# Sums of the key and query weights by accumulating DMA, eight weight slots, a new order, and the softmax division on VectorE

## The chip, the cores and the metric

The kernel runs on all eight cores of one Trainium2 chip. Each core takes two of the 16 batch entries and works alone: there is no exchange between cores. The metric is the time of one execution on the device in microseconds, that of the slowest core. The engines of a core are named TensorE (PE in the profile; PEld its weight loads), VectorE (DVE), ScalarE (ACT), GpSimd (POOL) and SyncE (SP, which only issues transfers here).

## The reference

A tower of three blocks, in float32:

```
h = gelu(groupnorm(conv7(x)))            # x 64 x 2048 per entry, 128 channels out
h = conv1x1(depthwise5(h, stride 2) + b) # 128 x 1024
h = gelu(groupnorm(h))
n = layernorm(h)                         # over the 1024 features of each of 128 tokens
q, k, v = n @ Wq, n @ Wk, n @ Wv         # 16 heads of 64
q, k = rotary(q), rotary(k)
h = h + (softmax(causal(q k^T) / 8) v) @ Wo
n = layernorm(h)
gate = top 16 of 64 experts, softmax of their scores
h = h + 2 * ((n @ A^T) * gate) @ B^T     # A 512 x 1024, B 1024 x 512
```

Four square matrices of 1024 x 1024 and A and B, 20 MB in all, are read by every core.

## The kernel before, in words

Every product is made of three products of 16-bit halves: an operand is split into a high part (ScalarE's copy to float16) and a low part (VectorE subtracts the high part from the scaled original, `low`, line 1241), and high x high, high x low and low x high are added in PSUM. The scale that a float16 high part needs is a power of two taken from the sum of the squares of the weight matrix: ScalarE squares a piece (`square`, line 496), TensorE adds the partitions up (`total`, line 916), and VectorE makes the scale in some eight small operations (`kq_scale`, `one_scale`).

The weights come in 20 pieces of 128 x 2048 numbers (1 MB): 0 to 3 are V's, 4 to 11 those of K and Q in turn (two of them for each four heads), 12 to 15 the output projection's, 16 to 19 A and B. SyncE loads them in order into six slots `raw0` to `raw5`, piece p into slot p mod 6; a load waits until the piece that was there is done with (`load_piece`, line 363). The rotary embedding is built into K and Q: from each pair of neighbouring weight columns the kernel needs the sum and the difference. GpSimd forms them (`plus_or_minus`, line 421: two operations a piece) in two extra tiles `plus_minus`, and K/Q's high and low parts are taken from these.

The stages follow one another: convolution of both entries with first norm and gelu; depthwise products; second norm, gelu, layer norm; transposes and V; then the attention, a loop of eight steps j of two heads for both entries; then the output projection, second layer norm, the experts. The order on each engine is written out by hand and is fixed; semaphores tie the engines together. One step of the attention:

- TensorE: three quarters of the K/Q projection of step j+1, the scores of step j, the last quarter; transposes of the probabilities of j-1; their product with V for j-2. Totals of squares stand in between: that of pieces 10 and 11 ahead of the scores of step 1, that of the output weights at the end of step 4.
- VectorE: row maxima (`maxima`, line 1341), half a piece of low parts, rotation of step j+1 (`rotate`), the reciprocal of the row sums (`invert`), low parts of K/Q (`qk_part`), of the probabilities (`pt_part`) and of the attention's output (`o_part`), another half piece.
- ScalarE: four exponentials (`exps`), high parts, one high part of a weight piece, one square.
- GpSimd: probabilities times the reciprocal (`divide`, line 449), and sums.

The output projection's parts (`project_out`, line 898) wait for `ow_low`, the number of output pieces whose low part is there: (last + 1) // 2 for the head pairs up to `last`. Two parts of it stand ahead of the scores of step 7.

## Time and profile before

| | |
|---|---|
| median of 2 runs | 216.94 us (216.01 to 217.86) |
| the profiled execution | 217.0 us; span of its slowest core 215.2 us |
| busy, share of the span | TensorE 86%, VectorE 77%, ScalarE 61%, GpSimd 26% |
| chain that ended last | VectorE 40%, TensorE 17%, issue 17%, ScalarE 12%, GpSimd 5%, DMA 4% |
| moved by DMA | 25.46 MB, 118 GB/s over the span |

The span runs from the first to the last instruction of the core; the execution's time has 1.8 us more. A busy share is an average over stages with different limits. The chain is followed back from the last instruction, at each step to what released it; "issue" is time in which the engine waited for nothing that the profile shows.

### The profile page before, as it was taken

Reading aid. Unit: us, or ns where it says so; the run is one execution under the profiler, and the core shown is the slowest. Engines: PE = TensorE matmul, PEld = TensorE weight load, DVE = VectorE, ACT = ScalarE, POOL = GpSimd, SP = SyncE. Lnnn points to the kernel's source line nnn. Section 1 sums busy time; section 2 is a strip of 40 time slices with the busy share of each in tenths; the row PEclk is TensorE's granted clock in tenths of the full one; section 3 lists DMA queues with packets and bytes.
Section 4 is the critical chain, followed back from the end, with each engine's and each line's share of the span. In section 5 each row is a group of like instructions: output and inputs, shape, how many; then the busy total and the mean of one; then the engine's idle time right before and its main releaser. Section 6 shows DMA issues by size and latency. Waiting matters only on the chain.

```text
span 215.2 us, 3224 instructions; the slowest of 8 cores (210.9 to 215.2 us)
## 1 busy us (share of the span) xinstructions
PE 185.3 (86%) x1214; PEld 121.1 (56%) x1214; DVE 166.2 (77%) x295; ACT 130.6 (61%) x189; POOL 55.8 (26%) x48
## 2 busy tenths in 40 slices
PE   7889499958599969997689698799969899999993
PEld 2566378836454434486468486688825344545441
DVE  0667666676795897989998898889988868978952
ACT  3362682190475859839866949899986439526200
POOL 1009100435534101761644918101110101010000
PEclk9999669999859979999889879999999999999999
DMA  5999994000005749774142350500064000000022
GB/s 149 202 219 337 362 332 169 0 2 0 0 3 184 235 174 283 295 221 172 24 174 62 132 199 2 195 3 0 5 215 175 0 3 0 3 0 2 0 101 97
DMA packets 5056, 25.46 MB, mean 118 GB/s; under 512 B 800, under 2 KB 928, under 8 KB 2480
## 3 DMA queue, kind: packets, MB, share of 16 engines
q1 hardware_dynamic: 5040, 25.24, 36.4%
q8 instruction: 10, 0.16, 0.3%
q14 instruction: 6, 0.05, 0.1%
HBM read 24.19 MB, written 1.05 MB: 117 GB/s over the span
## 4 chain that ended last, share of the span: by engine, by line
DVE 40%; PE 17%; issue 17%; ACT 12%; POOL 5%; DMA 4%; SPq 3%; POOLq 0%; DVEq 0%; ACTq 0%
DVE kq L1242 9%; DVE vo_lo L1242 5%; ACT prob L593 5%; DMA xs<-x 4%; PE banks L728 3%; DVE qk_lo L1116 3%; POOL rstd L446 3%; ACT kq L488 3%; PE banks L824 2%; DVE mx L1343 2%; SPq L361 2%; PE banks L816 2%; PE banks L817 2%; DVE exp_i L1219 2%; DVE xn L1210 2%
## 5 line engine op out<-in xcount | busy, mean ns | idle before, releaser
L728 PE MATMUL banks<-xt_hi,kq 128*128 128x256 f16 x256 | 46.6, 282 | 0.0
L505 ACT ACTIVATE square_out<-raw 128x2048 bf16<-128x2048 f32 x20 | 38.1, 1907 | 4.3 <-DMA raw<-w_all 3.8
L433 POOL TENSOR_TENSOR plus_minus<-raw 128x1024 f32<-128x1024 f32 x16 | 32.0, 2008 | 29.0 <-DVE kq L1242 29.0
L728 PE MATMUL banks<-xt_lo,kq 128*128 128x256 f16 x128 | 36.0, 282 | 0.0
L1242 DVE SCALAR_TENSOR_TENSOR kq<-plus_minus,scl,kq 128x1024 f16<-128x1024 f32 x16 | 26.7, 1686 | 3.5 <-ACT kq L488 3.4
L728 PEld LDWEIGHTS banks<-xt_hi,kq 128*128 128x128 f16 x256 | 26.0, 101 | 4.6 <-issue 0.2
L446 POOL TENSOR_TENSOR rstd<-var,half_neg 128x1 f32<-128x1 f32 x8 | 6.4, 806 | 54.4 <-DVE var L1194 29.1
L593 ACT ACTIVATE prob<-banks,nb,unscale 128x128 f32<-128x128 f32 x32 | 14.2, 455 | 10.2 <-DVE nb L1346 10.2
L488 ACT ACTIVATE kq<-plus_minus,scl 128x2048 f16<-128x2048 f32 x8 | 15.9, 1998 | 6.9 <-DVEq L1275 6.9
L1242 DVE SCALAR_TENSOR_TENSOR vo_lo<-raw,scl,vo_hi 128x1024 f16<-128x1024 f32 (+1 forms) x12 | 19.5, 1631 | 0.0
L755 PE MATMUL banks<-split,cwh_dup 128*128 128x512 f32 x56 | 16.0, 429 | 1.8 <-issue 0.9
L454 POOL TENSOR_TENSOR pn<-prob,rinv 128x512 f32<-128x512 f32 x8 | 9.6, 1195 | 30.4 <-DVE rinv L1353 30.4
L488 ACT ACTIVATE vo_hi<-raw,scl 128x2048 f16<-128x2048 f32 x8 | 15.9, 2001 | 0.0
L755 PEld LDWEIGHTS banks<-split,cwh_dup 128*128 128x128 f32 x56 | 11.3, 206 | 5.4 <-issue 1.9
L728 PEld LDWEIGHTS banks<-xt_lo,kq 128*128 128x128 f16 x128 | 12.9, 101 | 1.7
L728 PE MATMUL banks<-vo_hi,o_hi 128*128 128x512 f16 x32 | 12.1, 380 | 1.5 <-DVE vo_lo L1242 1.5
L816 PE MATMUL banks<-vo_hi,xt_hi 128*128 128x512 f16 x32 | 12.7, 398 | 0.0
L817 PE MATMUL banks<-vo_hi,xt_lo 128*128 128x512 f16 x32 | 12.6, 395 | 0.0
L728 PE MATMUL banks<-vo_hi,o_lo 128*128 128x512 f16 x32 | 12.1, 379 | 0.0
L728 PE MATMUL banks<-vo_lo,o_hi 128*128 128x512 f16 x32 | 12.1, 379 | 0.0
L1116 DVE TENSOR_TENSOR qk_lo<-qk,qk_hi 128x512 f16<-128x512 f32 x8 | 9.7, 1217 | 2.9 <-ACT qk_hi L488 2.9
L488 ACT ACTIVATE kq<-raw,scl 128x2048 f16<-128x2048 f32 x4 | 7.9, 1996 | 5.6 <-DVEq L1292 5.6
(170 smaller groups left out, 390.5 us busy)
## 6 DMA issues: line engine op xcount, KB each, us to landing
raw<-w_all SPq DMA_DIRECT2D x20, 1024.0 KB, 6.1
out<-plus_minus SPq DMA_DIRECT2D x4, 256.0 KB, 2.2
xs<-x SPq DMA_DIRECT2D x2, 252.8 KB, 6.9
xs<-x SPq DMA_DIRECT2D x2, 252.5 KB, 8.2
xn<-token_w SPq DMA_DIRECT2D x1, 448.0 KB, 4.4
xs<-x SPq DMA_DIRECT2D x1, 259.5 KB, 7.8
xs<-x SPq DMA_DIRECT2D x1, 259.2 KB, 7.0
xn<-token_w SPq DMA_DIRECT2D x1, 256.0 KB, 5.3
```

The costliest lines, as they stand in the source:

```text
L433: pool.tensor_tensor(out=dst[:, :, s, :], in0=src[:, :, :, 0], in1=src[:, :, :, 1], op=(ALU.add, ALU.subtract)[s]).then_inc(sums_made, 1)
L446: pool.tensor_tensor(out=rstd[:, i:i + 1], in0=var[:, i:i + 1], in1=half_neg[:, :], op=ALU.pow).then_inc(root_made, 1)
L454: pool.tensor_tensor(out=pn[:, :, :], in0=prob[:, :, :], in1=rinv[:, :].unsqueeze(2).to_broadcast([P, NH, P]), op=ALU.mult).then_inc(divid ...
L488: return act.activation(dst, src, ACT.Copy, **kw)
L505: act.activation(square_out[:, :], raw[piece % RING][:, :], ACT.Square, accum_out=sq[:, sq_col(piece):sq_col(piece) + 1]).then_inc(squared, 1)
L593: act.activation(prob[:, c, :], s_ps[:, hh, b * P:(b + 1) * P], ACT.Exp, bias=nb[:, c:c + 1], scale=u_exp[j // 2], accum_out=rsum[:, c:c + ...
L728: last = pe.matmul(o, l, r, start=first, stop=end)
L755: pe.matmul(dst, cwh_dup[:, k * H:(k + 1) * H], split[b][:, t0 + k:t0 + k + BLK], start=(k == 0), stop=False)
L816: pe.matmul(dst, xt_hi[:, k, tokens], vo_hi[:, c:c + BLK], start=k == 0, stop=False)
L817: pe.matmul(dst, xt_lo[:, k, tokens], vo_hi[:, c:c + BLK], start=False, stop=False)
L1116: return dve.tensor_tensor(out=dst, in0=src, in1=hi, op=ALU.subtract)
L1242: return dve.scalar_tensor_tensor(out=dst, in0=src, scalar=scl[:, scale_col:scale_col + 1], in1=hi, op0=ALU.mult, op1=ALU.subtract)
```

## The change

- **Sums by DMA.** The K and Q pieces are laid out in memory with their even columns first and their odd ones behind. When a piece is squared, its odd half is negated in place (pieces 4 to 6 by ScalarE, 7 to 11 by VectorE), and GpSimd issues two DMAs of 512 KB, which add the other half from memory to each half: even + odd and even - odd. GpSimd's elementwise sums and the tiles `plus_minus` are gone. ScalarE and VectorE take their parts from the slot itself.
- **Eight slots.** Two more slots lie where the convolution's tiles were; the first loads into them wait for the depthwise products. A K/Q slot is free when the low part is made.
- **Order.** VectorE takes both elementwise operations that GpSimd had for the second entry (the input's low part and the second half of the gelu's). The m_lo products, casts, V's high and low products, totals and many squares change places; the warm-up matmuls ahead of V go from eight to three.
- **Division.** VectorE divides behind its reciprocal (`divide`), ahead of `qk_part`.

```diff
-RING = 6
+RING = 8
...
 def load_piece(p):
     last = p - RING
+    if last == -2:
+        sp.wait_ge(dw_done, 2 * B)
     if last in V_PIECES:
         sp.wait_ge(vw_low, last + 1)
     elif last in KQ_PIECES:
-        sp.wait_ge(squared, last + 1)
-        sp.wait_ge(sums_made, 2 * (last - KQ_PIECES[0] + 1))
-    elif last in O_PIECES:
-        sp.wait_ge(ow_low, last - O_PIECES[0] + 1)
+        sp.wait_ge(kq_low, last - KQ_PIECES[0] + 1)
...                                                # GpSimd
+            def add_other_half(i):
+                piece = KQ_PIECES[i]
+                pool.wait_ge(negated, i + 1)
+                slot, half = raw[piece % RING], PIECE // 2
+                pool.dma_start(slot[:, 0:half], w_all[piece][:, half:PIECE],
+                               accum_op=ALU.add).then_inc(sums_in[i], 16)
+                pool.dma_start(slot[:, half:PIECE], w_all[piece][:, 0:half],
+                               accum_op=ALU.add).then_inc(sums_in[i], 16)
...
             roots(0, 2)
-            ...                                    # all sums, late g, divide(j)
+            add_other_half(0)
+            roots(2, 6)
+            for i in range(1, 2 * NKQ):
+                add_other_half(i)
             roots(6, 8)
...                                                # ScalarE
             def kq_weight(n, which):
                 act.wait_ge(kq_scaled, n + 1)
-                act.wait_ge(sums_made, 2 * (2 * n + which + 1))
+                act.wait_ge(sums_in[2 * n + which], 32)
...
-                copy(kq_part(n, which, 0), pm[which][:, :], scale=scl[:, col:col + 1]).then_inc(kq_high, 1)
+                copy(by_group(kq_part(n, which, 0)), kq_sums(n, which),
+                     scale=scl[:, col:col + 1]).then_inc(kq_high, 1)
...                                                # TensorE, start
-            depthwise(0, 0, lambda: average(0, 1, stat1, stat1_made))
             total(v_total, V_PIECES, v_totalled)
+            depthwise(0, 0, lambda: average(0, 1, stat1, stat1_made), cut=2)
...
-            keep_warm(bank(6), 8)
-            project_v(0, 0, early=lambda: average(1, 1, stat2, stat2_made))
...
+            keep_warm(bank(6), 3)
+            project_v_high(0, 0)
+            project_v_high(0, 1)
+            total(kq_total[0], KQ_PIECES[0:2], kq_totalled)
+            project_v_low(0, 0)
+            transpose_xn(1)
+            project_v_low(0, 1)
+            project_v_high(1, 0)
+            project_v_low(1, 0)
...                                                # VectorE
+            def negate(i):
+                piece = KQ_PIECES[i]
+                dve.wait_ge(squared, piece + 1)
+                odd = raw[piece % RING][:, PIECE // 2:PIECE]
+                dve.tensor_scalar(out=odd, in0=odd, scalar1=-1.0, scalar2=None, op0=ALU.mult).then_inc(negated, 1)
...
-            def invert(j):
+            def divide(j):
                 dve.wait_ge(exp_made, (j + 1) * NH)
+                chain.link(dve.reciprocal(rinv[:, :], rsum[:, :]))
                 if j > 0:
-                    dve.wait_ge(divided, j)
-                dve.reciprocal(rinv[:, :], rsum[:, :]).then_inc(inverted, 1)
+                    dve.wait_ge(pt_made, j)
+                dve.tensor_tensor(out=pn[:, :, :], in0=prob[:, :, :],
+                                  in1=rinv[:, :].unsqueeze(2).to_broadcast([P, NH, P]),
+                                  op=ALU.mult).then_inc(divided, 1)
```

**ScalarE at the first step of the attention.** `raw4` and `raw5` are pieces 10 and 11 before; in the change these are `raw2` and `raw3`. `prob` is the four exponentials of a step. Before:

```order
L488 ACTIVATE qk_hi0<-qk32 128x512
L505 ACTIVATE square_out,sq<-raw4 128x2048
L505 ACTIVATE square_out,sq<-raw5 128x2048
L593 ACTIVATE prob,rsum<-banks,nb,unscale 128x128 x4
L488 ACTIVATE qk_hi1<-qk32 128x512
L488 ACTIVATE kq0<-plus_minus0,scl 128x2048
L505 ACTIVATE square_out,sq<-raw0 128x2048
L593 ACTIVATE prob,rsum<-banks,nb,unscale 128x128 x4
L488 ACTIVATE qk_hi0<-qk32 128x512
```

With the change:

```order
L446 ACTIVATE qk_hi0<-qk32 128x512
L446 ACTIVATE kq1<-raw7,scl 128x2048
L563 ACTIVATE prob,rsum<-banks,nb,unscale 128x128 x4
L446 ACTIVATE qk_hi1<-qk32 128x512
L446 ACTIVATE kq0<-raw0,scl 128x2048
L463 ACTIVATE square_out,sq<-raw2 128x2048
L463 ACTIVATE square_out,sq<-raw3 128x2048
L563 ACTIVATE prob,rsum<-banks,nb,unscale 128x128 x4
```

The two squares have moved from ahead of the first exponentials to the end of the step, behind the copy of piece 8 (`kq0<-...`), and the square of piece 12 is gone from it.

**ScalarE at steps 3 and 4.** Before, where `raw3` is piece 15 and `raw4` piece 16:

```order
L488 ACTIVATE kq1<-plus_minus1,scl 128x2048
L505 ACTIVATE square_out,sq<-raw3 128x2048
L593 ACTIVATE prob,rsum<-banks,nb,unscale 128x128 x4
L488 ACTIVATE qk_hi1<-qk32 128x512
L488 ACTIVATE pt_hi1<-banks 128x512
L488 ACTIVATE o_hi<-banks 128x256
L505 ACTIVATE square_out,sq<-raw4 128x2048
L488 ACTIVATE vo_hi<-raw0,scl 128x2048
L593 ACTIVATE prob,rsum<-banks,nb,unscale 128x128 x4
L488 ACTIVATE qk_hi0<-qk32 128x512
```

With the change, where `raw6` is piece 14, `raw7` piece 15 and `raw0` piece 16:

```order
L463 ACTIVATE square_out,sq<-raw6 128x2048
L563 ACTIVATE prob,rsum<-banks,nb,unscale 128x128 x4
L446 ACTIVATE qk_hi1<-qk32 128x512
L446 ACTIVATE pt_hi1<-banks 128x512
L446 ACTIVATE o_hi<-banks 128x256
L463 ACTIVATE square_out,sq<-raw7 128x2048
L463 ACTIVATE square_out,sq<-raw0 128x2048
L563 ACTIVATE prob,rsum<-banks,nb,unscale 128x128 x4
L446 ACTIVATE qk_hi0<-qk32 128x512
L446 ACTIVATE pt_hi0<-banks 128x512
L446 ACTIVATE o_hi<-banks 128x256
L446 ACTIVATE vo_hi<-raw4,scl 128x2048
```

The square of piece 15 has moved from step 3 behind the copies of step 4, and the first copy of an output piece (`vo_hi<-raw0`) from step 4 to step 5.

**VectorE at steps 5 and 6.** `mx` are the row maxima of the next step, `vo_lo` half a piece of the output projection's low parts. Before, from the end of step 5, where `raw0` to `raw2` are pieces 12 to 14:

```order
L1116 TENSOR_TENSOR o_lo<-banks,o_hi 128x256
L1242 SCALAR_TENSOR_TENSOR vo_lo<-raw0,scl,vo_hi 128x1024
L1242 SCALAR_TENSOR_TENSOR vo_lo<-raw1,scl,vo_hi 128x1024
L1343 TENSOR_REDUCE mx<-banks 128x4
L1346 TENSOR_SCALAR nb<-mx,unscale 128x4
L1242 SCALAR_TENSOR_TENSOR vo_lo<-raw1,scl,vo_hi 128x1024
L1332 TENSOR_TENSOR qk32<-banks,cst 128x512
L1353 RECIPROCAL rinv<-rsum 128x4
L1116 TENSOR_TENSOR qk_lo1<-qk32,qk_hi1 128x512
L1116 TENSOR_TENSOR pt_lo1<-banks,pt_hi1 128x512
L1116 TENSOR_TENSOR o_lo<-banks,o_hi 128x256
L1242 SCALAR_TENSOR_TENSOR vo_lo<-raw2,scl,vo_hi 128x1024
```

With the change, from the end of step 5, where `raw4` and `raw5` are pieces 12 and 13:

```order
L1214 SCALAR_TENSOR_TENSOR vo_lo<-raw4,scl,vo_hi 128x1024
L1320 TENSOR_REDUCE mx<-banks 128x4
L1323 TENSOR_SCALAR nb<-mx,unscale 128x4
L1309 TENSOR_TENSOR qk32<-banks,cst 128x512
L1328 RECIPROCAL rinv<-rsum 128x4
L1331 TENSOR_TENSOR pn<-prob,rinv 128x512
L1088 TENSOR_TENSOR qk_lo1<-qk32,qk_hi1 128x512
L1088 TENSOR_TENSOR pt_lo1<-banks,pt_hi1 128x512
L1088 TENSOR_TENSOR o_lo<-banks,o_hi 128x256
L1214 SCALAR_TENSOR_TENSOR vo_lo<-raw4,scl,vo_hi 128x1024
L1214 SCALAR_TENSOR_TENSOR vo_lo<-raw5,scl,vo_hi 128x1024 x2
L1320 TENSOR_REDUCE mx<-banks 128x4
```

By the maxima of step 6 one half is done where it was three, and by those of step 7 four where it was five; the last three of these now stand right ahead of the maxima.

## Rows read from the trace of the kernel before

**Rows 1.** The head of the page.
```profile
span 215.2 us, 3224 instructions; the slowest of 8 cores (210.9 to 215.2 us)
```

**Rows 2.** Costliest groups (page), and groups by form, VectorE: busy us, mean ns.
```profile
L433 POOL TENSOR_TENSOR plus_minus<-raw 128x1024 f32<-128x1024 f32 x16 | 32.0, 2008 | 29.0 <-DVE kq L1242 29.0
...
L1242 DVE SCALAR_TENSOR_TENSOR kq<-plus_minus,scl,kq 128x1024 f16<-128x1024 f32 x16 | 26.7, 1686 | 3.5 <-ACT kq L488 3.4
L1151 DVE TENSOR_TENSOR gscale<-rstd,prm 128x1 f32<-128x1 f32 x4 | 4.0, 1001 | 2.4 <-POOL rstd L446 2.4
L1219 DVE TENSOR_SCALAR exp_i<-exp_t 128x2 int32<-128x2 int32 x4 | 4.0, 992 | 0.1
L1131 DVE TENSOR_TENSOR moments<-moments,b 128x1 f32<-128x1 f32 x2 | 2.2, 1110 | 0.1
L1142 DVE TENSOR_TENSOR var<-banks,neg_mean 128x1 f32<-128x1 f32 x4 | 0.6, 158 | 0.1
L1210 DVE TENSOR_SCALAR xn<-h_res,ln_mv,rstd 128x1024 f32<-128x1024 f32 x4 | 4.8, 1202 | 2.7 <-POOL rstd L446 2.7
```

**Rows 3.** Timeline, VectorE: start us, duration us, line, what.
```profile
75.08 0.81 DVE L1210 TENSOR_SCALAR xn<-h_res,ln_mv,rstd 128x1024 f32<-128x1024 f32 x1 [0.66 <-POOL rstd L446]
107.60 1.28 DVE L1242 SCALAR_TENSOR_TENSOR kq<-plus_minus,scl,kq 128x1024 f16<-128x1024 f32 x1
112.10 0.66 DVE L1116 TENSOR_TENSOR qk_lo<-qk,qk_hi 128x512 f16<-128x512 f32 x1
```

**Rows 4.** Timeline, TensorE: start us, duration us, line, what, idle before.
```profile
24.50 0.56 PE L769 MATMUL banks<-moments,cst 128*128 128x3 f32 x2 [2.97 <-DVE moments L1132]
61.10 3.62 PE L928 MATMUL banks<-v_hi 128*128 128x512 f16 x8
142.52 0.39 PE L923 MATMUL banks<-sq,cst 128*128 128x4 f32 x2
146.69 0.38 PE L864 MATMUL banks<-mask_bf,ident_bf 128*128 128x256 bf16 x2
159.07 0.38 PE L728 MATMUL banks<-vo_hi,o_hi 128*128 128x512 f16 x1 [0.84 <-DVE vo_lo L1242]
160.14 0.38 PE L728 MATMUL banks<-vo_hi,o_lo 128*128 128x512 f16 x1
```

**Rows 5.** Timeline, ScalarE.
```profile
31.59 1.92 ACT L505 ACTIVATE square_out<-raw 128x2048 bf16<-128x2048 f32 x1 [0.58 <-DMA raw<-w_all]
140.47 1.91 ACT L505 ACTIVATE square_out<-raw 128x2048 bf16<-128x2048 f32 x1
145.86 1.91 ACT L505 ACTIVATE square_out<-raw 128x2048 bf16<-128x2048 f32 x1
```

**Rows 6.** Busy time by stretch, 24 to 30 us: then granted clock, DMA share, GB/s.
```profile
24.00:30.00 6.00, 5.50 (x14) 4.47 (x15) 3.83 (x10) 4.83 (x5) 0.56 (x1) 0.50 1.00 325
```

**Rows 7.** Timeline, VectorE in the attention: row maxima of steps 0, 1, 4 to 7, two others.
```profile
106.75 0.68 DVE L1343 TENSOR_REDUCE mx<-banks 128x4 f32<-128x512 f32 x1
116.51 0.68 DVE L1343 TENSOR_REDUCE mx<-banks 128x4 f32<-128x512 f32 x1
141.81 0.68 DVE L1343 TENSOR_REDUCE mx<-banks 128x4 f32<-128x512 f32 x1
148.82 0.68 DVE L1343 TENSOR_REDUCE mx<-banks 128x4 f32<-128x512 f32 x1
154.07 0.41 DVE L1116 TENSOR_TENSOR o_lo<-banks,o_hi 128x256 f16<-128x256 f32 x1
156.79 0.68 DVE L1343 TENSOR_REDUCE mx<-banks 128x4 f32<-128x512 f32 x1
163.56 0.68 DVE L1343 TENSOR_REDUCE mx<-banks 128x4 f32<-128x512 f32 x1
173.62 0.75 DVE L1368 SCALAR_TENSOR_TENSOR h_res<-banks,unscale,h_res 128x512 f32<-128x512 f32 x1 [1.93 <-PE banks L728]
```

**Rows 8.** DMA issues (page): KB each, median us from issue to landing.
```profile
raw<-w_all SPq DMA_DIRECT2D x20, 1024.0 KB, 6.1
```

More of the change, by code:

```diff
@@ L290, in audio_tower_kernel @@
     vw_low = sem("vw_low")
-    sums_made = sem("sums_made")
+    negated = sem("negated")
+    sums_in = [sem(f"sums_in{i}") for i in range(2 * NKQ)]
     kq_high = sem("kq_high")
@@ L801, in transpose_xn, with project_v_high @@
                     last.then_inc(xt_ps_made, 1)
-            def project_v(b, f, early=None, late=None):
+            def project_v_high(b, f, between=None):
                 pe.wait_ge(xt_low, 2 * (b + 1))
@@ L809, in project_v @@
                 for k in range(KC):
-                    if k == 4 and early:
-                        early()
+                    if k == 4 and between:
+                        between()
                     if b == 0 and k % 4 == 0:
@@ L1249, in v_scale, with v_weight @@
                 dve.sem_inc(v_scaled, 1)
-            def v_weight(i):
+            def v_weight(i, halves=(0, 1)):
                 dve.wait_ge(vw_high, i + 1)
-                c = slice(i * PIECE, (i + 1) * PIECE)
-                low(vo_lo[:, c], raw[V_PIECES[i] % RING][:, :], V_, vo_hi[:, c]).then_inc(vw_low, 1)
+                c = slice(halves[0] * PIECE // 2, (halves[-1] + 1) * PIECE // 2)
+                at = slice(i * PIECE + c.start, i * PIECE + c.stop)
+                done = low(vo_lo[:, at], raw[V_PIECES[i] % RING][:, c], V_, vo_hi[:, at])
+                if 1 in halves:
+                    done.then_inc(vw_low, 1)
             def router_norm():
@@ L1279, in kq_weight @@
                 for half in halves:
-                    c = slice(half * PIECE // 2, (half + 1) * PIECE // 2)
-                    done = low(kq_part(n, which, 1)[:, c], pm[which][:, c], KQ_ + 2 * n + which,
-                               kq_part(n, which, 0)[:, c])
+                    done = low(by_group(kq_part(n, which, 1))[:, :, half], kq_sums(n, which)[:, :, half],
+                               KQ_ + 2 * n + which, by_group(kq_part(n, which, 0))[:, :, half])
                 if 1 in halves:
@@ L1390, in _, with split_second_x @@
             split_x(2)
[L1391 to L1396 removed]
+            def split_second_x(i):
+                c0, c1 = max(XCUT[1][i], 1), XCUT[1][i + 1]
+                dve.wait_ge(x_in[1][i], 32)
+                dve.tensor_copy(split[1][0:CIN, XCUT[1][i]:c1], xs[1][0:CIN, XCUT[1][i]:c1])
+                dve.wait_ge(pair_made, len(x_in[0]) + i + 1)
+                subtract(split[1][CIN:P, c0:c1], xs[1][CIN:P, c0 - 1:c1 - 1],
+                         pair[1][CIN:P, c0 - 1:c1 - 1].bitcast(F32)).then_inc(x_split, 1)
+            conv_stats(0, 0)
+            split_second_x(0)
             conv_stats(0, 1)
@@ L1456, in _ @@
                 maxima(j)
[L1457 removed]
+                if j < 5:
                     weight_half(3 + j, 1)
```

256 lines of the change are left out of this document (108 added, 148 removed).

## The prediction

> **What bounds the kernel now.** I read the head of the page and the groups first, then the timelines of the engines around every place where an engine sat idle. The profiled span is 215.2 us [rows 1] and its run took 217.0 us, within 0.1 us of the median of 216.94; the sum below is made against 217.0, so 1.8 us lie outside the span and stay. The reader should see in the groups that VectorE is slow beside GpSimd: a half piece of K/Q low parts takes 1.28 us when it is alone, while its group of 16 has a mean of 1.686 and GpSimd's 16 sums take 2.0 us each [rows 2, 3]. A one-column operation takes 0.158 us, but gscale has a mean of 1.001, exp_i 0.992 and the shifted moments 1.110 [rows 2]. So up to the attention VectorE holds everybody up. In the attention the step is a ring: row maxima on VectorE, exponentials and copies on ScalarE, projections and scores on TensorE. Its period is 7.0 us from step 4 to 5 and 6.8 from 6 to 7 [rows 7], and in the places where a total of squares stands in TensorE's queue the square is only just there: the one of piece 15 starts at 140.47 and the total of the output weights at 142.52 [rows 4, 5].
>
> **The start, up to row maxima 0 (106.75 [rows 7]).** All of this lies on the path, since each piece releases the next.
> - The first average waited 2.97 us for VectorE at 24.50 [rows 4]. The five m_lo products and two casts are moved behind it, the two batch-1 subtractions (1.2 each) are put before it; I count it at 21.7: +2.8. With the gap gone the 6 us at granted clock 0.50, the lower level of 1.2 GHz [rows 6], shrink: +2.4.
> - But the total of V's squares is now ahead of the depthwise products, and piece 3 lands only at 31.59 [rows 5]; its square ends at 33.65, the convolutions would end at 31.0. TensorE idles: -2.7. After a comparable gap of 2.97 the clock was low [rows 4, 6], so I charge the first six products half speed: -1.4. The average now stands after six products, not nine: +0.7. Second average so +1.8; the half-speed rest of the products: -2.2.
> - Contention that goes with GpSimd's elementwise work: gscale 4 x (1.001 - 0.158) = +3.4; moments 2 x 0.95, less its own 0.1, +1.7; one of the two slow exp_i, half of 4 x 0.83 = +1.7; the first of four xn, group 4.8 against 4 x 0.81, +1.5; the K/Q halves have 16 x 0.41 = 6.5 too much, but I count only one instance of 1.6, as the others lie beside V's projection [rows 2, 3].
> - Warm-up matmuls 8 to 3: eight took 3.62 [rows 4]; three at the upper level some 0.65: +3.0.
> - VectorE's three negations before the attention: the nearest row is xn, also one 1024-wide input with scalars, 0.81 [rows 3]; bounds 0.66 and 1.28 [rows 3]. 3 x 0.8 = -2.4. ScalarE's three lie in its idle time.
> - V's low parts still arrive one by one (some 2.5 us each, two halves of 1.28 [rows 3]), TensorE waits some 2.6 us for the last, and the clock falls again: -2.5.
>
> The late subtraction that GpSimd gave VectorE (1.2) is covered by TensorE's depthwise products; without that cover it would cost its 1.2. Sum: 1.8 - 2.2 + 3.4 + 1.7 + 1.7 + 1.5 + 1.6 + 3.0 - 2.4 - 2.5 = 7.6. V's products in the new order (all high ones first) save some wait that I put at 1: I take **8.5 us gained**. Bounds: 6 if the clock stays low longer; 13.7 if it never falls (4.7 back) and V's order gives 1.5.
>
> **The attention.** Times are from the row maxima of a step, t. The exponentials end at t+2.8. Moving the division to VectorE is nearly free: qk_lo alone takes 0.66 [rows 3] and ran at 1.3 beside GpSimd's division; now division 0.66 and qk_lo 0.66 follow one another, and VectorE is through with o_lo at 154.07 + 0.41 - 148.82 = t+5.66 as before [rows 7]. If the division were as slow as a contended one it would be 0.6 a step more. What costs is the order.
> - **Step 0.** The squares of pieces 10 and 11 are moved from ahead of the loop behind the copy of piece 8, and TensorE needs both before score 1. The copy starts at t+4.05 once the scale is there, ends at 6.0, two squares of 2.1 (1.91 and their read-out [rows 5]) end at 10.2, total and scores 1.1: t+11.3. Before: 116.51 - 106.75 = 9.76. **+1.5.**
> - **Steps 1 to 3.** Contended halves and exp_i go, two negations come: -0.5, -1.1, 0. **-1.6.**
> - **Step 4.** Piece 15's square now stands where piece 16's stood, 145.86, which is t+4.05 [rows 5, 7]. It ends at 6.15; the total follows; from the total to score 5 took 146.69 - 142.52 = 4.2 [rows 4]; with the scores and the wait 0.85: t+11.1, before 148.82 - 141.81 = 7.0. +4.1. TensorE idles nearly 4 us meanwhile, and at half speed for some 3 us loses another 1.6. **+5.7.**
> - **Step 5.** The scale of the output weights is computed behind o_lo (5.66, nine small operations, 1.1 to 6.8), ScalarE copies the first piece to 8.8, and VectorE's half piece of 1.28 stands before the next maxima: 10.0, before 156.79 - 148.82 = 8.0. **+2.0.**
> - **Step 6.** Behind o_lo three halves, to t+9.2. TensorE needs the second piece's before six products of the output projection (1.07 from the first to the sixth start, 1.45 with its end [rows 4]; before, the first waited 0.84 for the same thing), and the score is behind these: t+11.2, before 163.56 - 156.79 = 6.8. +4.4, clock +0.5. **+4.9.**
> - **Step 7.** Two more halves before pt_lo 7 (t+7.3, since the projection of head pair 4 needs piece 2, and the last transpose is behind it), two more before the last o_lo (t+13.4), then six and three products: first residual at t+15.1, before 173.62 - 163.56 = 10.1 [rows 7]. +5.0, clock +0.4. **+5.4.**
>
> Sum 1.5 - 1.6 + 5.7 + 2.0 + 4.9 + 5.4 = **17.9 us lost**, 15.4 of it if the clock never falls. Behind the first residual the two programs are alike.
>
> **The sums by DMA.** A piece's sum must land within about 8 us of its negation for piece 10, 15 for piece 11, 9.5 for piece 5, more for the others. No row shows such a DMA. Nearest is a plain load of the same 1 MB from HBM, 6.1 us to landing [rows 8]; two transfers whose destination is read as well are at most twice that, 12.2. I take the lower end, nearest in bytes from HBM: cost 0; cover is that slack. Only a page prices a DMA issued from GpSimd: by the Trainium skill's "DMA: Bandwidth & Descriptors", section on the anatomy of one DMA, about 2.0 us plus bytes over 436e3, thus an estimate of 3.2 us for a half and 6.4 for two in series, which leaves the sum as it is. The eight slots free the loads early, but after piece 5 no load is waited for before, so nothing is gained there: ScalarE's idle for a DMA at 31.59 is 0.58 [rows 5] and stays.
>
> 217.0 - 8.5 + 17.9 = 226.4, rounded to **226 us**.
>
> **The rivals.**
> - **A, the clock holds: not slower.** The mechanism is TensorE's granted clock in the new gaps, chiefly before the depthwise products and in step 4. If it stays at the upper level, 217.0 - 13.7 + 15.4 = 218.7. Against it: after 2.97 us of idle the stretch 24 to 30 ran at 0.50 [rows 4, 6]. For it: the warm-ups stay, and the gaps may be shorter than I place them. It decides where the start gains over about 11 us. 0.24.
> - **B, the sums are slow.** At 12.2 us each, in series, piece 10's sum comes 4 late and piece 11's 24.4 - 15.6 = 8.8; total 226.4 + 8.8 = 235. It decides from 8 us a piece. The Trainium skill's "DMA: Bandwidth & Descriptors", rules for kernel authors, says that an accumulating DMA reads its destination and writes it later; no run here shows what that costs. For it: doubled traffic. Against it: the DMA engines are idle through most of the attention. 0.09.
> - **C, faster.** If the loop's waits cost half (7.7), because work behind a late score is done when it comes, and the start gives 13.7: 211. In step 4 TensorE itself is the late one, which speaks against it. 0.09.
>
> **How the numbers follow.** The forecast has 0.58, its own range 221 to 231 (start 6 to 11, clock terms 0 to 5 in the loop). The range must also reach A and, for C and B, as far as keeps 2 in 10 outside: 215 to 232 leaves out most of both. A comparison can tell about 2%, 4.3 us: slower is above 221.3, faster below 212.6. Slower: 0.56 of the forecast's and B's 0.09, 0.65. Within 2%: A and the forecast's rest, 0.26. Faster 0.09.
>
> **What would show it.** First average near 21.7 and the total of V's squares near 33.7 behind a gap; gscale, exp_i and moments at 0.15 to 0.3; maxima 0 near 98; total of piece 10 and 11 behind their squares and a gap of 4 to 6 us before it; maxima 4 to 5 over 11 us apart, with the total of the output weights behind piece 15's square; steps 6 and 7 with vo_lo as TensorE's releaser; a VectorE division of 0.7. I am wrong if maxima 4 to 7 keep their old distances, if K/Q copies on ScalarE wait for a DMA, or if the start gains as much as the attention loses.

## The result, and the profile after

The changed kernel takes **235.5 us** (median of 11 runs, 234.4 to 241.3) against 217.4 for the kernel before (10 runs): ratio 1.084, 95% interval 1.079 to 1.088, slower. The forecast was 226 us, 215 to 232: the direction held, the size did not. The profiled execution took 234.0 us, its slowest core 232.2. The head of its page, its busy line and the two lines of the chain that ended last:

```profile
span 232.2 us, 3187 instructions; the slowest of 8 cores (226.5 to 232.2 us)
...
PE 189.2 (81%) x1209; PEld 122.1 (53%) x1209; DVE 152.8 (66%) x312; ACT 134.3 (58%) x192; POOL 21.5 (9%) x37
...
DMA 26%; PE 23%; DVE 21%; issue 10%; ACT 9%; SPq 4%; POOL 4%; POOLq 0%; DVEq 0%; ACTq 0%
DMA raw<-w_all 26%; PE banks L702 14%; DVE vo_lo L1214 3%; ACT square_out L463 3%; DVE kq L1214 3%; ACT prob L563 2%; SPq L368 2%; POOL rstd L433 2%; PE banks L1061 2%; PE banks L796 1%; DVE pn L1331 1%; DVE mx L1320 1%; DVE ln_bn L1163 1%; DVE pt_lo L1088 1%; ACT h_res L535 1%
```

VectorE fell from 77 to 66% busy and GpSimd from 26 to 9%, and yet the kernel is slower: no engine became the bound, they wait for one another, which a busy share does not show. DMA had 4% of the chain and has 26%. Three sums by DMA stand in that chain, of pieces 5, 8 and 11, with 15.0, 13.8 and 14.4 us; the fourth long DMA in it is a weight load of the first 30 us, 17.5.

The row maxima on VectorE of steps 0, 1, 4 to 7 and the first residual, which mark the steps of the attention as in [rows 7]:

```profile
97.64 0.68 DVE L1320 TENSOR_REDUCE mx<-banks 128x4 f32<-128x512 f32 x1
110.16 0.69 DVE L1320 TENSOR_REDUCE mx<-banks 128x4 f32<-128x512 f32 x1 [4.55 <-PE banks L708]
...
136.49 0.68 DVE L1320 TENSOR_REDUCE mx<-banks 128x4 f32<-128x512 f32 x1
150.72 0.69 DVE L1320 TENSOR_REDUCE mx<-banks 128x4 f32<-128x512 f32 x1 [8.91 <-PE banks L708]
160.57 0.68 DVE L1320 TENSOR_REDUCE mx<-banks 128x4 f32<-128x512 f32 x1
173.42 0.69 DVE L1320 TENSOR_REDUCE mx<-banks 128x4 f32<-128x512 f32 x1 [3.94 <-PE banks L708]
...
190.62 0.75 DVE L1348 SCALAR_TENSOR_TENSOR h_res<-banks,unscale,h_res 128x512 f32<-128x512 f32 x1 [1.95 <-PE banks L702]
```

Maxima 0 come 9.1 us earlier than before, the first residual 17.0 later. TensorE's rows at the three large gaps (the total of pieces 10 and 11, that of the output weights, the first part of the output projection):

```profile
108.33 0.59 PE L895 MATMUL banks<-sq,cst 128*128 128x2 f32 x2 [7.01 <-ACT square_out L463]
...
142.59 0.59 PE L895 MATMUL banks<-sq,cst 128*128 128x4 f32 x2 [6.94 <-ACT square_out L463]
...
167.23 0.58 PE L702 MATMUL banks<-vo_hi,o_hi 128*128 128x512 f16 x1 [7.24 <-DVE vo_lo L1214]
```

ScalarE now waits for sums by DMA (the copies of pieces 5, 6 and 8; those of pieces 10 and 11, in steps 2 and 3, start right behind the landing of their sums too, after 1.1 and 1.0 us of idle time):

```profile
76.41 2.00 ACT L446 ACTIVATE kq<-raw,scl 128x2048 f16<-128x2048 f32 x1 [6.63 <-DMA raw<-w_all]
...
87.40 2.00 ACT L446 ACTIVATE kq<-raw,scl 128x2048 f16<-128x2048 f32 x1 [2.08 <-DMA raw<-w_all]
...
102.29 2.00 ACT L446 ACTIVATE kq<-raw,scl 128x2048 f16<-128x2048 f32 x1 [1.25 <-DMA raw<-w_all]
```

Since cores differ by up to 6 us, I compare kernels by the mean of their eight cores. In some executions, whatever the kernel, cores of one die or of both get a lower clock and the time is some per cent longer; ratios leave these out, and hold_loads, hold_neg, pool_all, div_only and the three runs of pool_one have no ratio, as too few others were left. In the table "start" is the time of maxima 0, then the lengths of steps 0 to 7 from maxima to maxima (the last to the first residual), and their sum. From the first residual to the end of the span it is 41.6 to 41.9 us in all of them.

```
kernel           start   0     1     2     3     4     5     6     7    sum   span
before          104.8  9.76  9.55  8.47  7.28  7.01  7.97  6.77 10.05  66.9  213.3
after            97.8 12.36  9.20  8.93  8.30 13.30  9.85 12.40 16.15  90.5  230.0
squares_back     99.3  7.77  8.89  9.52  7.68  6.11  9.85 12.31 16.50  78.6  219.6
o_order_back     98.8 12.10  9.29  9.21  7.94 13.45  7.95  6.43 10.34  76.7  217.1
both_back        98.8  7.58  8.88  9.34  8.18  6.79  7.88  6.43 10.33  65.4  206.0
warm_gaps       100.8 11.95  9.32  9.29  7.70 11.17  9.85 11.22 16.71  87.2  229.6
warm_right       98.4 11.70  8.88  9.63  7.90 12.08  9.86 11.21 16.81  88.1  228.3
plain_sums       94.3  7.25  8.84  7.46  7.29  6.67  7.81  6.43 10.33  62.1  198.2
no_sums          93.9  7.26  8.73  7.29  7.28  6.67  7.81  6.43 10.33  61.8  197.5
hold_loads      101.0  8.73  8.89  9.45  7.67  6.71  7.85  6.44 10.33  66.1  208.7
hold_neg        100.8  9.24  8.06  7.59  7.81  6.67  7.80  6.43 10.33  64.0  206.4
pool_all        109.7  9.41  9.80  7.28  7.28  6.67  7.80  6.43 10.33  65.0  216.3
both_again       97.5  7.42  8.88  9.09  7.74  6.70  7.84  6.43 10.34  64.4  203.6
pool_one_again   95.1  7.89  7.91  7.37  7.60  6.68  7.80  6.43 10.34  62.0  198.8
div_gpsimd       98.2  7.39  9.12  9.65  7.54  7.05  7.74  6.77 10.05  65.3  205.2
div_only        105.1  9.52  9.36  8.08  7.28  6.68  7.80  6.44 10.34  65.5  212.5
```

So the change gained 7.0 us ahead of the attention and lost 23.6 in it, and the slowest core stands 2.2 above the mean, as before (1.9). The median of 235.5 lies 1.5 us above the profiled execution, which the table does not have. both_back and both_again are one kernel in two runs: their starts differ by 1.3 us and their loops by 1.0, so smaller differences between runs say little.

### The profile page after: what moved, and what is told of

It reads as the page before. It is cut to its first block, busy times and chain, and to the rows that moved or that the text cites. A ratio compares the mean times of both kernels' runs of the same rounds, so it can differ in the third digit from the quotient of the medians.

```text
span 232.2 us, 3187 instructions; the slowest of 8 cores (226.5 to 232.2 us)
## 1 busy us (share of the span) xinstructions
PE 189.2 (81%) x1209; PEld 122.1 (53%) x1209; DVE 152.8 (66%) x312; ACT 134.3 (58%) x192; POOL 21.5 (9%) x37
## 4 chain that ended last, share of the span: by engine, by line
DMA 26%; PE 23%; DVE 21%; issue 10%; ACT 9%; SPq 4%; POOL 4%; POOLq 0%; DVEq 0%; ACTq 0%
DMA raw<-w_all 26%; PE banks L702 14%; DVE vo_lo L1214 3%; ACT square_out L463 3%; DVE kq L1214 3%; ACT prob L563 2%; SPq L368 2%; POOL rstd L433 2%; PE banks L1061 2%; PE banks L796 1%; DVE pn L1331 1%; DVE mx L1320 1%; DVE ln_bn L1163 1%; DVE pt_lo L1088 1%; ACT h_res L535 1%
## 5 line engine op out<-in xcount | busy, mean ns | idle before, releaser
L702 PE MATMUL banks<-xt_hi,kq 128*128 128x256 f16 x256 | 49.0, 291 | 0.0
L1214 DVE SCALAR_TENSOR_TENSOR kq<-raw,scl,kq 128x1024 f16<-128x1024 f32 (+1 forms) x20 | 29.6, 1493 | 12.5 <-ACT kq L446 12.3
L446 ACT ACTIVATE kq<-raw,scl 128x2048 f16<-128x2048 f32 x12 | 23.9, 1998 | 18.0 <-DMA raw<-w_all 10.0
L702 PE MATMUL banks<-vo_hi,o_hi 128*128 128x512 f16 x32 | 13.9, 435 | 11.6 <-DVE vo_lo L1214 11.6
L1320 DVE TENSOR_REDUCE mx<-banks 128x4 f32<-128x512 f32 x8 | 5.5, 686 | 17.4 <-PE banks L708 17.4
L895 PE MATMUL banks<-sq,cst 128*128 128x2 f32 (+1 forms) x16 | 2.9, 253 | 15.7 <-ACT square_out L463 15.7
L702 PE MATMUL banks<-vo_lo,o_hi 128*128 128x512 f16 x32 | 13.9, 434 | 0.0
L702 PE MATMUL banks<-vo_hi,o_lo 128*128 128x512 f16 x32 | 13.9, 434 | 0.0
L796 PE MATMUL banks<-vo_lo,xt_hi 128*128 128x512 f16 x32 | 9.9, 460 | 3.4 <-DVE vo_lo L1214 3.4
L424 POOL DMA_DIRECT2D raw<-w_all x8 | 8.0, 998 | 47.0 <-DVE raw L1257 46.7
```

The source lines that it names most:

```text
L424: pool.dma_start(slot[:, 0:half], w_all[piece][:, half:PIECE], accum_op=ALU.add).then_inc(sums_in[i], 16)
L446: return act.activation(dst, src, ACT.Copy, **kw)
L702: last = pe.matmul(o, l, r, start=first, stop=end)
L796: last = pe.matmul(dst, xt_hi[:, k, tokens], vo_lo[:, c:c + BLK], start=False, stop=k == KC - 1)
L1214: return dve.scalar_tensor_tensor(out=dst, in0=src, scalar=scl[:, scale_col:scale_col + 1], in1=hi, op0=ALU.mult, op1=ALU.subtract)
L1320: chain.link(dve.tensor_reduce(out=mx[:, :].rearrange("p (h b) -> p h b", h=2), in_=s_ps[:, :, 0:GT].rearrange("p h (b t) -> p h b t", b=B ...
```

## Experiments: what the order costs

**squares_back.**

```diff
             square(9)
+            square(10)
             qk_part(0)
             kq_weight(1, 1)
+            square(11)
...
-                if j == 0:
-                    square(10)
                 if j < 4:
-                    square(11 + j)
+                    square(12 + j)
                 if j == 4:
-                    square(15)
                     square(16)
```

> The changed kernel, but the squares of pieces 10 and 11 stand ahead of the first exponentials again (10 behind square 9, 11 behind the copy of piece 7), and the square of piece 12+j stands at step j<4, that of 16 at step 4. Theory ORDER (a late square holds TensorE's total, and the score behind it; the clock falls behind that gap): the two gaps of TensorE of 7.0 us (101.3 to 108.3, 135.6 to 142.6) go; maxima 0 to 1 from 12.5 to about 9.8, maxima 4 to 5 from 14.2 to about 7.5; 235.5 - 9.4 = 226 us. Theory SUMS (the accumulating DMAs set the pace of the first steps): maxima 0 to 1 stay above 11.5, only the gap of step 4 goes, 229 us. Theory CLOCK (the low level comes by the time, not by the gap): under 4 us gained, 232 or more.

Measured 224.5 us, ratio to before 1.034 (1.017 to 1.050). Steps 0 and 4 fell to 7.8 and 6.1, the loop from 90.5 to 78.6: 11.9 us, where 9.4 were expected. ORDER holds for these two steps. In step 2, at 9.5 us against 8.5 before, the wait for a sum is still there.

**o_order_back.** The edit moves `one_scale(O_, ...)` to step 4, `o_weight` on ScalarE to steps 4, 5, 5, 6, and VectorE's halves to their places in the kernel before:

```diff
+                if j != 5:
+                    weight_half(3 + j, 1)
...
-                if j == 6:
-                    o_weight(0, 1)
-                    o_weight(1, 0)
-                    o_weight(1, 1)
...
+                if j == 5:
+                    weight_half(3 + j, 1)
+                if j != 4:
+                    weight_half(4 + j, 0)
```

> The changed kernel, but the scale of the output weights, their copies on ScalarE and their low parts on VectorE stand where they stood before (scale at step 4, copies 1, 2, 1 at steps 4, 5, 6, halves spread over steps 5 to 7). ORDER: maxima 5 to 6, 6 to 7 and 7 to the first residual go from 9.9 + 12.9 + 17.2 = 39.9 back to about 8 + 7 + 10.5; 235.5 - 14.5 = 221 us. The rival, that the lower clock of the last steps has its own cause: the granted clock stays under 0.75 from 164 us on and less than 7 us is gained, 229.

Measured 222.1 us, ratio to before 1.024 (1.008 to 1.041): steps 5 to 7 fell from 38.4 to 24.7, 13.7 us. The granted clock of its slowest core was 1.00 from 158 to 182 us, so it had not been low there for a cause of its own.

**both_back** is both edits at once.

> Both of these edits in one. ORDER: the two costs add, 235.5 - 9.4 - 14.5 = 211.5 us, faster than the kernel before by 2 to 3%, with a mean clock over 0.95. If the sums by DMA or the division on VectorE have a price of their own in the loop, 215 to 219, with ScalarE's copies of the K/Q pieces waiting for a DMA in steps 0 to 3.

Measured 210.0 us, ratio 0.966 (0.960 to 0.973) and, on another chip as **both_again**, 209.7, ratio 0.962 (0.958 to 0.966): faster than both kernels. The two costs add: 11.9 + 13.7 = 25.6 against 25.1 for both. With the order restored the loop takes 65.4 us, 1.5 less than before: putting the order back takes away the whole loss in the attention, though the sums still cost something there (see below). TensorE's groups show the waits that went, of the totals for ScalarE's squares and of the output projection for VectorE's low parts (the last number of a row, us in all): first the changed kernel, then both_back.

```profile
L895 PE MATMUL banks<-sq,cst 128*128 128x2 f32 (+1 forms) x16 | 2.9, 253 | 15.7 <-ACT square_out L463 15.7
L702 PE MATMUL banks<-vo_hi,o_hi 128*128 128x512 f16 x32 | 13.9, 435 | 11.6 <-DVE vo_lo L1214 11.6
```

```profile
L898 PE MATMUL banks<-sq,cst 128*128 128x2 f32 (+1 forms) x16 | 2.5, 225 | 1.7 <-ACT square_out L463 1.7
L705 PE MATMUL banks<-vo_hi,o_hi 128*128 128x512 f16 x32 | 12.2, 380 | 0.7 <-DVE vo_lo L1217 0.7
```

> The kernel of both_back once more, on the same chip as pool_one_again: 210 us, ratio 0.967, so 2 to 2.5% slower than pool_one_again, which would be the price of the one sum that is waited for in the start.

## Experiments: the clock

**warm_gaps** and **warm_right** put matmuls whose result nobody uses into TensorE's gaps. The diff is that of warm_right.

```diff
                 if j == 1:
+                    keep_warm(bank(2), 26)
                     total(kq_total[3], KQ_PIECES[6:8], kq_totalled)
...
+                    keep_warm(bank(2), 32)
                     project_out(0, 0, 2)
...
                 if j == 4:
+                    keep_warm(bank(2), 28)
                     total(o_total, O_PIECES, o_totalled, (kq_scaled, NKQ))
```

> The changed kernel with 26, 28 and 32 matmuls of 512 columns into an unused bank, ahead of the total of step 0, of the total of the output weights and of the first part of the output projection in step 7; at the upper level they take 5.5, 6 and 6.8 us, less than the gaps they stand in (7.0, 6.9, 7.2; they add work that the result does not need). CLOCK term of my sum: the stretches behind the gaps run at 1.00 and give back some 1 + 3 + 3 us: 228.5. If the clock falls for another reason than the idle time, or the gap is all that counts, 234 to 237.

Measured 236.3 us, not 228.5. I had set the first group one total too early (at `j == 0`), where TensorE was busy: it took 5.77 us there, the start grew by 3.0 us and the loop shrank by 3.3. The corrected kernel:

> The changed kernel with the 26, 28 and 32 matmuls again, the first group now ahead of the total of step 1 (pieces 10 and 11), where TensorE idles from 101.3 to 108.3; before it stood one total too early, on busy time. CLOCK: maxima 0 to 1 from 12.5 to 11.3, 4 to 5 from 14.2 to 11.2, 6 to 7 from 12.9 to 11.2, 7 to the first residual from 17.2 to 16.5: 235.5 - 6.5 = 229 us. Rival (the clock counts for nothing on the path): 234 to 236.

Measured 233.6 us, ratio to before 1.078 (1.069 to 1.086), where 229 were expected. The stretch behind the gap of step 4, of the changed kernel and then of warm_right (busy time of each engine, granted clock, DMA share, GB/s):

```profile
144.00:152.00 8.00, 8.00 (x60) 5.98 (x58) 0.92 (x2) 0.92 (x3) 0.00 (x0) 0.69 0.00 0
```

```profile
148.00:152.00 4.00, 4.00 (x39) 3.52 (x37) 0.00 (x0) 0.00 (x0) 0.00 (x0) 1.00 0.00 0
```

Behind the filled gap the clock was at its upper level of 2.4 GHz, and the loop shrank by 2.4 us only, of 23.6. The gaps are waits for ScalarE and VectorE, and a faster TensorE only waits longer in the next one. The 2.4 are a lower bound: in step 4 the unneeded matmuls outlasted the square on five of the eight cores, by 0.7 to 3.0 us, 1.0 in the mean of the eight, and in step 7 a wait of 3.56 us for `vo_lo` that I had not filled still had a clock of 0.50 behind it on the slowest core (180 to 184 us). Rival A's price for the loop is out: with these gaps filled the kernel is still 16 us slower than before. Its 4.7 us of clock in the start were not tested, and are not enough to make up for that.

## Experiments: the sums by DMA

All of these start from both_back, so what adding costs was measured there and not in the changed kernel itself. **no_sums** leaves the transfers out (the other half is not added), **plain_sums** lets the same transfers overwrite instead of add (the sums are missing). The diff is the first of plain_sums's two transfers:

```diff
-                pool.dma_start(slot[:, 0:half], w_all[piece][:, half:PIECE],
-                               accum_op=ALU.add).then_inc(sums_in[i], 16)
+                pool.dma_start(slot[:, 0:half], w_all[piece][:, half:PIECE]).then_inc(sums_in[i], 16)
```

> The kernel with both orders back, but GpSimd issues no sum DMAs: it signals at once (the other half is not added). Theory SUMS BY TRAFFIC: 8 MB of transfers less, the loads land in 6 to 7 us again instead of 10, ScalarE's waits for a DMA (8.5 us for piece 5, then the K/Q pieces of steps 2) go, maxima 0 comes 5 to 6 us earlier than 100.2 and step 2 takes 8.5 instead of 10.9: 210 - 8 = 202 us. Rival: the start is held by V's low parts and by VectorE, so the wait is only moved: 208 to 210.

> The kernel with both orders back, but the 16 DMAs of 512 KB that GpSimd issues are plain ones (they overwrite the half instead of adding to it; same bytes from memory, same queue). If ADDING is what is slow, a half lands in 3 to 6 us instead of 11.6, and most of the gain of no_sums is had: 203 to 205. If the TRAFFIC or GpSimd's queue is what is slow, 9 to 11 us a half and 208 to 210.

Measured 201.2 us, ratio 0.926 (0.919 to 0.933), and 202.6 us, ratio 0.931 (0.925 to 0.937), against 210.0. The difference of 1.4 us between the two is within the noise; the adding costs 7.4. Of the mean span's 7.8 us against both_back, 4.5 lie in the start and 3.3 in the loop, in steps 2 and 3 above all; against both_again, the same kernel, it is 5.4, with 3.2 and 2.3. DMA rows of the two pages (KB each, median us from issue to landing), both_back, then plain_sums:

```profile
raw<-w_all SPq DMA_DIRECT2D x20, 1024.0 KB, 10.3
raw<-w_all POOLq DMA_DIRECT2D x16, 512.0 KB, 11.6
```

```profile
raw<-w_all SPq DMA_DIRECT2D x20, 1024.0 KB, 10.0
raw<-w_all POOLq DMA_DIRECT2D x16, 512.0 KB, 9.6
```

The time came out as ADDING said, the landing as TRAFFIC said: a plain half takes 9.6 us in the median, not 3 to 6, and both_again's adding ones have a median of 9.5. The price hangs on the few sums that are waited for. The second halves of pieces 5 and 6 (minimum and maximum) in both_again, then in plain_sums:

```profile
DMA to landing us min/median/max: 17.2/21.1/25.0
```

```profile
DMA to landing us min/median/max: 11.3/15.3/19.3
```

In the mean of the eight cores the second half of piece 5 landed after 14.9 us in the changed kernel, 15.1 in both_back and 14.8 in both_again, and after 10.2 with plain transfers. That is where the start's 3.2 to 4.5 us come from: on the slowest core ScalarE's copy of piece 5 waited 8.5 us for it in both_back and 3.3 in plain_sums.

**quiet_dma** times one alone, when no other transfer is under way on the core (one execution):

```diff
+            for n, accum in enumerate((None, ALU.add)):
...
+                pool.dma_start(slot[:, 0:half], w_all[0][:, half:PIECE], **how).then_inc(lone[n], 16)
+                pool.wait_ge(lone[n], 16)
+            pool.dma_start(slot[:, 0:half], ..., accum_op=ALU.add).then_inc(lone[2], 16)
+            pool.dma_start(slot[:, half:PIECE], ..., accum_op=ALU.add).then_inc(lone[2], 16)
+            pool.wait_ge(lone[2], 32)
```

> The kernel with both orders back, with four DMAs of 512 KB more that GpSimd issues when the low parts of the output weights are half done, some 145 to 165 us, when the DMA engines are nearly idle, into a slot that nobody reads any more: one plain, then one adding, each alone, then two adding ones together. If an adding DMA is slow by itself: plain 3 to 4 us to landing, adding 6 to 8, the pair 10 to 14. If only the load beside it makes it slow: all 3 to 4, the pair 5 to 7.

The landing line of the two lone DMAs (the plain one is the minimum, the adding one the maximum), then those of the first and the second of the pair:

```profile
DMA to landing us min/median/max: 3.3/4.7/6.2
...
DMA to landing us min/median/max: 5.2/5.2/5.2
...
DMA to landing us min/median/max: 8.5/8.5/8.5
```

Alone, 512 KB take 3.3 us plain and 6.2 adding on this core, 3.3 to 4.2 and 5.2 to 6.2 on the eight; the pair is through 9.0 us after its first issue (161.31 to 170.3). The Trainium skill's "DMA: Bandwidth & Descriptors", section on the anatomy of one DMA, gives 2.0 us plus bytes over 436e3, an estimate of 3.2 us, and the plain one agrees. In the changed kernel the second halves of pieces 5 and 6, issued at 61.36 and 62.77 us beside loads of 1 MB, landed after 15.0 and 24.6 us:

```profile
DMA to landing us min/median/max: 15.0/15.0/15.0
...
DMA to landing us min/median/max: 24.6/24.6/24.6
```

The four halves of pieces 5 and 6, issued within 2.5 us, landed 5 to 6 us apart, at 70.0, 76.4, 82.2 and 87.4. So both answers hold: a lone adding transfer takes 1.3 to 1.9 times a plain one, and the second of a pair, 8.5 us when it is quiet, takes 15.0 beside the loads. The sum of piece 6 took longer still, 25 us from its first issue, and its copy is the one that waited 2.08 us above.

**hold_loads** keeps the loads from piece 9 on back until the sum of piece 5 is there; **hold_neg** also negates pieces 10 and 11 in step 0.

```diff
+                if last == 1:
+                    sp.wait_ge(sums_in[1], 32)
...
-                if j == 1:
+                if j == 0:
                     negate(6)
                     negate(7)
```

> The kernel with both orders back; the load of piece 9, and with it all later ones, waits until the sum of piece 5 has landed. Adding was shown to cost 7.5 us by plain_sums. If an adding DMA is slow because loads of 1 MB share the 16 DMA engines with it, the sum of piece 5 lands 6 us earlier, ScalarE's wait of 8.5 us for it falls to 2 to 3, and maxima 0 comes 3 to 4 us earlier: 206. If it is slow by itself, its landing moves by under 2 us and the held loads make the squares late: 210 to 213.

> As hold_loads, and pieces 10 and 11 are negated in step 0 instead of step 1, so that their sums start some 8 us earlier. The adding costs 2 us in steps 2 and 3 (9.34 and 8.18 against 7.46 and 7.29 with plain DMAs, mean of the cores); that should go, for 0.7 to 1.4 more in step 0: 1 to 2 us under hold_loads, 204.5. If the DMA engines are the limit, the sums compete with loads 12 to 15 and the steps stay.

Measured 213.4 and 210.7 us; I go by the cores' means. In hold_loads the second half of piece 5 now landed after 9.0 us, as in the quiet pair, and ScalarE's wait for it fell to 0.95 us. But the held loads then ran beside the sum of piece 7, and its copy waited 8.07 us:

```profile
72.89 2.00 ACT L448 ACTIVATE kq<-raw,scl 128x2048 f16<-128x2048 f32 x1 [0.95 <-DMA raw<-w_all]
...
100.59 2.00 ACT L448 ACTIVATE kq<-raw,scl 128x2048 f16<-128x2048 f32 x1 [8.07 <-DMA raw<-w_all]
```

The wait moved from one sum to the next that stands in the way; its start is 2 us later than both_back's. My expectations of 206 and 204.5 were wrong. The earlier negation did what was expected of it: step 2 fell from 9.45 to 7.59 and hold_neg is 2.3 us below hold_loads in the mean.

**pool_all** and **pool_one** sum in place without DMA, all eight pieces or piece 5 alone (and negate 10 and 11 in step 0):

```diff
+                if i in ON_POOL:            # GpSimd
+                    pool.wait_ge(squared, piece + 1)
+                    pool.tensor_tensor(out=even, in0=even, in1=odd, op=ALU.add).then_inc(added_up, 1)
...
+                if i in ON_POOL:            # VectorE, instead of the negation
+                    dve.wait_ge(added_up, ON_POOL.index(i) + 1)
+                    dve.scalar_tensor_tensor(out=odd, in0=odd, scalar=-2.0, in1=even, op0=ALU.mult,
+                                             op1=ALU.add).then_inc(sums_in[i], 32)
```

> As both_back, but all eight sums are made in place by GpSimd and VectorE, no DMA adds: 16 transfers of 512 KB less, eight elementwise additions on GpSimd and 1.3 instead of 0.7 on VectorE for each piece (three more for those that ScalarE negated). CONTENTION term of my sum: gscale, exp_i, moments that fall beside GpSimd's additions take about 1 us again instead of 0.16 to 0.3. Loads land in 6 to 7 us. Time: 201.2 (no sums) + about 7 us on VectorE, partly on the path: 206. If contention and VectorE cost as much as the adding DMAs do, 210.

Measured 219.8 us, 10 more than with the adding DMAs, against an expected 206 to 210: 11 us more in the start, where VectorE is busy 57.7 of the 64 us from 44 to 108. Groups of the changed kernel, by form, and then of pool_all:

```profile
L1214 DVE SCALAR_TENSOR_TENSOR kq<-raw,scl,kq 128x1024 f16<-128x1024 f32 x16 | 20.2, 1280 | 12.5 <-ACT kq L446 12.3
L1123 DVE TENSOR_TENSOR gscale<-rstd,prm 128x1 f32<-128x1 f32 x4 | 0.6, 160 | 2.7 <-POOL rstd L433 2.7
L1182 DVE TENSOR_SCALAR xn<-h_res,ln_mv,rstd 128x1024 f32<-128x1024 f32 x4 | 3.2, 812 | 2.5 <-POOL rstd L433 2.5
```

```profile
L1222 DVE SCALAR_TENSOR_TENSOR kq<-raw,scl,kq 128x1024 f16<-128x1024 f32 x16 | 24.4, 1541 | 4.3 <-ACT kq L454 4.2 <-DVE unscale L1218 0.2
L1131 DVE TENSOR_TENSOR gscale<-rstd,prm 128x1 f32<-128x1 f32 x4 | 2.8, 706 | 2.7 <-POOL rstd L441 2.7
L1190 DVE TENSOR_SCALAR xn<-h_res,ln_mv,rstd 128x1024 f32<-128x1024 f32 x4 | 5.3, 1317 | 2.4 <-POOL rstd L441 2.4
L429 POOL TENSOR_TENSOR raw<-raw 128x1024 f32<-128x1024 f32 x8 | 21.6, 2722 | 30.2 <-ACT square_out L471 30.2
```

The contention term of the sum is shown: with elementwise work on GpSimd the same operations of VectorE stretch again, and without it gscale is 0.160 us four times, against 1.001 in [rows 2].

> As both_back with pieces 10 and 11 negated in step 0, but the sum of piece 5 alone is made in place without DMA: GpSimd adds the halves (2 us), VectorE makes even + odd - 2 odd (1.3 us) ahead of the low part of piece 4. If the wait for the sum of piece 5 is all that adding costs in the start, maxima 0 comes at 95 to 96 (mean of cores; 98.8 in both_back, 94.3 with plain DMAs) and the time is 205. If the later sums then are late in turn, 208 to 210.

Measured 208.4 us (204.7 to 211.8) for pool_one. The same kernel took 211.3 us (202.0 to 213.1) as **pool_one_again** and 214.1 as **pool_one_more**, there against 224.4 of the kernel before.

> The kernel of pool_one once more, for its ratio: piece 5 summed in place by GpSimd and VectorE, the other seven by adding DMAs, orders of the loop as before, pieces 10 and 11 negated in step 0. From its undisturbed runs 205 us, against 217.4 of before: ratio 0.944.

> The kernel of pool_one for its ratio, since only one undisturbed run of pool_one_again was had (202.0 us, cores 197 to 200 us). 202 to 205 us against 217.5: ratio 0.93 to 0.945.

214.1 against 224.4 is a ratio of 0.954, without an interval, where 0.93 to 0.945 were expected. By the cores' means of pool_one_again's profiled execution, one of 202.0 us, its start is 95.1, 2.4 below both_again's 97.5, and its span 198.8 against 203.6; of that, 2.4 lie in the loop, where it also has the earlier negation of pieces 10 and 11. That it beats both_back is likely but not shown, and by how much stays open.

## Experiments: the division

**div_gpsimd** gives the division back to GpSimd in both_back; **div_only** moves nothing but the division in the kernel before.

```diff
-                if j > 0:
-                    dve.wait_ge(divided, j)
-                dve.reciprocal(rinv[:, :], rsum[:, :]).then_inc(inverted, 1)
+                chain.link(dve.reciprocal(rinv[:, :], rsum[:, :]))
+                if j > 0:
+                    dve.wait_ge(pt_made, j)
+                dve.tensor_tensor(out=pn[:, :, :], ..., op=ALU.mult).then_inc(divided, 1)
```

> The kernel with both orders back, but GpSimd divides again (reciprocal on VectorE). My sum made the division nearly free: 0 to 0.6 us a step, so 208 to 213 (same within 2%). If VectorE is the bound of the loop once the order is restored, the eight divisions of 0.69 us come off it: 205. If GpSimd's port shares slow VectorE, as in the kernel before (a half piece at 1.69 instead of 1.28), 213 to 215.

> The kernel before, with nothing changed but the division: VectorE does it behind its reciprocal, GpSimd keeps its sums. The two kernels with the new start differ by 0.1% (210.26 and 210.0). If that holds with GpSimd's sums beside it: 217, same. If VectorE, 77% busy here, is the bound of the loop: eight times 0.69 less the time that GpSimd slowed its neighbours, 219 to 221.

Measured 210.3 us (both_back 210.0) and 217.3 (before 217.8 in that batch). Expected were 208 to 213 and 217. The division costs nothing measurable in either place.

## Why the prediction was wrong, point by point

The sum was -8.5 and +17.9; the means of the cores give -7.0 and +23.6, 7.2 us more. The rest of the miss of 9 us is the 1.5 between the median and the profiled execution and a little of the slowest core.

- **The sums by DMA, put at 0: the step that failed.** They cost 7.4 us in both_back. I kept the lower end as the value, a plain load of 1 MB at 6.1 us [rows 8], with 8 to 15 us of slack as cover. The row was of a kernel whose DMA engines had less to do, and adding came on top. Alone, the pair takes 9.0 us; beside the loads piece 5's took 16 us from first issue to landing, against a slack of 9.5, and piece 6's 25. I had also written that the DMA engines are idle through most of the attention. That is true from 145 us on; from 60 to 100 us, where the sums of pieces 5 to 9 run, their busy share is 0.98 to 1.06, and 1.04 from 120 to 128, where that of piece 11 does. Before, it was 0.38 from 96 to 104 us. The eight slots themselves bring the loads forward into that time: the last one is issued at 139 us instead of 159. Rival B had the mechanism and, by luck, the time (235), but put all of it on pieces 10 and 11, in steps 2 and 3; the runs put 4.5 us in the start, on piece 5, and 3.3 in the loop, 2.8 of them in steps 2 and 3.
- **The start, 8.5.** With plain transfers it gains 10.5 (104.8 to 94.3), so the other terms together were 2.0 too small, and the adding took 3.5 (97.8 in the changed kernel). Of TensorE's rows in the changed kernel

```profile
20.91 0.35 PE L739 MATMUL banks<-moments,cst 128*128 128x3 f32 x2 [0.38 <-DVE moments L1104]
...
31.80 0.36 PE L895 MATMUL banks<-sq,cst 128*128 128x4 f32 x2 [1.79 <-ACT square_out L463]
```

the first average came 3.6 us earlier than in [rows 4] (at 20.91; 21.7 expected), and the total of V's squares stood behind a gap, as said, but of 1.79 us, at 31.80 and not 33.7, as piece 3 landed at 29.65 instead of 31.59. The granted clock behind that gap was 0.50 (34 to 36 us), as charged, so what rival A needed did not happen here. Maxima 0 at 97.64 (98 expected) are right only because two errors met. That the contention goes with GpSimd's elementwise work is shown by pool_all. The other terms of the start were not tested singly, nor were the eight slots by themselves.
- **Steps 0 and 4, +1.5 and +5.7.** The mechanism was right, the squares before the total. Step 0 lost 2.6; ScalarE's copy of piece 8, ahead of the squares, waited 1.25 us for its sum. Step 4 lost 6.3. Against the kernel with its order restored the squares cost 11.9 us, since both steps would otherwise have become shorter than before; the sum credited that only to steps 1 to 3.
- **Steps 1 to 3, -1.6.** Measured +1.1. It is in steps 2 and 3, where the copies of pieces 10 and 11 wait for their sums; step 1, with piece 9, got shorter. With plain DMAs the three steps take 23.6, which is what the sum had (23.7).
- **Steps 5 to 7, +2.0, +4.9, +5.4.** Measured +1.9, +5.6, +6.1. TensorE waits for VectorE's `vo_lo`, as said; the three terms together were 1.3 us small in 12.3. In step 6 it waited 7.24 us for the second half of the first output piece already, so all twelve products of both parts stood behind that gap, at a granted clock of 0.50 (164 to 172 us), where the sum had six at the end.
- **Clock terms in the loop, 2.5.** warm_right gives back 2.4, a lower bound.
- **Division, nearly free.** It is.
- **Rival C, faster.** Its condition, that the waits of the loop cost half, was not met: they cost more than the forecast had.

The range ended 3.5 us short: rival B stood at 235 with a chance of 0.09 and was left outside. Its upper end for a piece's cost, 12.2 us, was itself below what pieces 5 and 6 took.

## What to carry to other kernels

Follow a moved instruction to who waits for it: three squares, and the scale, copies and half pieces of low parts of the output weights, put later in the queues of ScalarE and VectorE, cost 25 us with no work added; with them back, the rest of the same change was 3.5% faster than before. Price a transfer that replaces compute by its latency beside the other transfers of that moment, not by a lone one, and only where its result is next in line. Here, making one transfer fast by holding others back moved the wait, and unneeded matmuls in the gaps gave back little, since the gaps were waits for other engines.
